# Twelve tiles of the normalised input turned by DMA transposes, with the 1 MB loads issued at other moments

**Profile.** One profiled execution on the slowest core, in us unless ns is written; L12 is line 12 of the kernel. 1 busy time (PEld: TensorE's weight loads), 2 busy tenths in 40 slices (PEclk: granted clock), 3 DMA queues, 4 the chain that ended last, 5 costly groups with the idle time before them and its releaser, 6 DMA issues.

```text
span 1381.5 us, 22105 instructions
## 1 busy us (share of the span) xinstructions
PE 1357.0 (98%) x7463; PEld 667.0 (48%) x7463; DVE 966.0 (70%) x2686; ACT 860.1 (62%) x2063; POOL 339.3 (25%) x305
## 2 busy tenths in 40 slices
PE   5999999999999999999999999999999999999998
PEld 2554445554444444444444444444444444445443
DVE  7678633334777777877769777777777777777674
ACT  4562535555766767666666667666667676767673
POOL 2155613321062303530216203241303030303000
PEclk9999999999999999999999999999999999999999
DMA  7885356651668565865657554657454555555557
GB/s 228 270 288 183 100 163 211 204 171 48 129 132 169 103 125 118 162 137 96 137 98 175 102 123 92 152 100 153 93 122 92 122 101 129 100 122 97 103 106 198
DMA packets 396112, 191.79 MB, mean 139 GB/s; under 512 B 337185, under 2 KB 353569, under 8 KB 395873
## 3 DMA queue, kind: packets, MB, share of 16 engines
q1 hardware_dynamic: 390320, 171.76, 54.1%
q0 software_dynamic: 5680, 18.62, 5.1%
HBM read 71.06 MB, written 35.39 MB: 77 GB/s over the span
## 4 chain that ended last, share of the span: by engine, by line
PE 91%; DVE 4%; DMA 3%; ACT 1%; issue 0%; SPq 0%; DVEq 0%
PE gen L1257 31%; PE sco L1257 23%; PE outb L1257 15%; PE att L1257 14%; PE sco L1286 4%; DMA low_half<-low_half 2%; PE gen L1286 1%; DVE high_half L1173 1%; DVE low_half L1213 1%; PE att L1346 1%; ACT high_half L773 1%; DMA yrows<-high_half 1%; PE att L1302 0%; PE outb L1346 0%; DVE bn L866 0%
## 5 line engine op out<-in xcount | busy, mean ns | idle before, releaser
L773 ACT ACTIVATE high_half<-high_half,negmax,score_scale 128x160 f32<-128x160 f32 (+15 forms) x512 | 307.6, 602 | 222.8 <-DVE negmax L1179 222.2
L1173 DVE CUSTOM_DVE_ANT_0 high_half<-sco,causal 128x160 f32<-128x160 f32 (+15 forms) x512 | 197.7, 438 | 236.2 <-PE sco L1257 236.2
L801 ACT ACTIVATE low_half<-high_half,rinv 128x160 f16<-128x160 f32 (+15 forms) x512 | 224.2, 510 | 59.7 <-DVE rinv L1222 57.5
L511 POOL TENSOR_SCALAR high_half<-high_half,cscale 128x512 f32<-128x512 f32 x64 | 100.8, 1574 | 640.5 <-ACT high_half L745 339.9
L1213 DVE SCALAR_TENSOR_TENSOR low_half<-high_half,rinv,low_half 128x160 f16<-128x160 f32 (+15 forms) x512 | 254.6, 558 | 2.1 <-ACT low_half L801 2.1
L1257 PE MATMUL gen<-xt,high_half 128*128 128x512 f16 x1116 | 255.9, 379 | 0.0
L1257 PE MATMUL gen<-high_half,low_half 128*128 128x512 f16 x1020 | 233.9, 379 | 0.0
L1257 PE MATMUL att<-low_half,high_half 128*128 128x512 f16 x960 | 228.1, 379 | 3.5 <-DMA low_half<-low_half 3.5
L1257 PE MATMUL sco<-high_half,low_half 128*128 128x32 f16 (+15 forms) x1536 | 200.7, 279 | 1.0 <-DVE rowmax L1173 1.0
L1257 PEld LDWEIGHTS gen<-xt,high_half 128*128 128x128 f16 x1116 | 108.1, 98 | 118.8
L1257 PEld LDWEIGHTS gen<-high_half,low_half 128*128 128x128 f16 x1020 | 99.8, 98 | 120.4
(11 more groups left out here) (152 smaller groups left out, 1375.5 us busy)
## 6 DMA issues: line engine op xcount, KB each, us to landing
yrows<-high_half SPq DMA_DIRECT2D x39, 256.0 KB, 2.9
vrows<-high_half SPq DMA_DIRECT2D x32, 256.0 KB, 3.5
krows<-high_half SPq DMA_DIRECT2D x32, 256.0 KB, 2.2
high_half<-in_L_attn_w_q_dram SPq DMA_DIRECT2D x8, 1024.0 KB, 6.2
high_half<-krows SPq DMA_DIRECT2D x32, 256.0 KB, 3.2
high_half<-vrows SPq DMA_DIRECT2D x32, 256.0 KB, 3.5
high_half<-in_L_attn_w_o_dram SPq DMA_DIRECT2D x8, 1024.0 KB, 6.2
low_half<-in_L_ffn_W_e_dram SPq DMA_DIRECT2D x6, 1024.0 KB, 7.9
```

The lines of the kernel that those rows point to most:

```text
L511: pool.tensor_scalar(src, src, cscale[:, col:col + 1], None, ALU.mult).then_inc(pool_chain, 1)
L773: last = act.activation(row, row, ACT.Exp, bias=negmax[:, i, c:c + 1], scale=score_scale[:, (it // B) % 2:(it // B) % 2 + 1], accum_out=ro ...
L801: last = act.activation(ps_split[i][:, HI, c, 0:w], pr[i][:, at:at + w], ACT.Copy, scale=rinv[:, i, c:c + 1])
L1173: ins = dve.tensor_tensor_reduce(pr[i][:, a:a + w], sco[score_bank(f)][:, at:at + w], causal[:, S - w:S], 1.0, LOWEST, ALU.add, ALU.max, r ...
```

**Old kernel.**

| | before |
|---|---|
| median of 3 runs | 1385.75 us (1385.39 to 1392.34) |
| profiled execution, its own time | 1383.34 us |
| its span | 1381.5 us |
| TensorE busy | 1357.0 us (98%) |
| VectorE busy | 966.0 us (70%) |
| ScalarE busy | 860.1 us (62%) |
| DMA queue of SyncE: packets, MB, share of 16 engines | 390320, 171.76, 54.1% |
| chain that ended last: TensorE, VectorE, DMA, ScalarE | 91%, 4%, 3%, 1% |

**Computes.**

```python
xn = _layernorm(x, axis=-1)
x = x + _L0_attn_ref(xn, L0_attn_w_q, L0_attn_w_k, L0_attn_w_v, L0_attn_w_o) + _L0_ffn_ref(xn, L0_ffn_W_gate, L0_ffn_b_gate, L0_ffn_W_e, L0_ffn_b_e)
# attention
q = (hidden_states @ w_q).reshape(B, S, Hkv, g, D)
k = (hidden_states @ w_k).reshape(B, S, Hkv, D)
v = (hidden_states @ w_v).reshape(B, S, Hkv, D)
...
# experts
logits = x @ W_gate + b_gate
_, top_idx = jax.lax.top_k(logits, TOP_K)
y_all = jax.nn.relu(jnp.einsum('bsd,edh->bseh', x, W_e) + b_e)
y = jnp.take_along_axis(y_all, top_idx[..., None], axis=2)
return y.mean(axis=2)
```

**Patch.**

- Tiles 4 to 15 are no longer turned by `turn_x` and copied by `copy_xt`. SyncE issues a DMA transpose from `xs` to `xt` as soon as `low(t)` is done, at the fill of `low(t)` (f = 4 to 7, 12 to 15, 20 to 23), on the same queue as all stores and loads, and stores the tile's rows right behind it. Tiles 0 to 3 are turned as before.
- What reads `xt`, and what reuses `xs`, waits for these transposes.
- The 1 MB loads are issued at other fills: the second key weights at f = 0 (before 2), the second value weights at 8 (before 7), the last batch of x at 9 (before 4), six expert loads at 10, 11, 16, 17, 18, 19 (before 12, 14, 16, 18, 20, 22), and expert 7 at 24 (before 10).

```diff
+        xt_turned = [sem(f"xt_turned{i}") for i in range(QT)]
...
-        HI_AT, LOW_AT, TURN_AT, COPY_AT, ROW_AT = ({f: t for b in range(1, B) for f, t in tile_at(first, b).items()}
-                                                  for first in (3, 4, 5, 6, 5))
+        HI_AT, LOW_AT = ({f: t for b in range(1, B) for f, t in tile_at(first, b).items()} for first in (3, 4))
...
             for f in range(FILLS_KV):
                 store_kv(f)
-                if f in ROW_AT:
-                    store_rows(ROW_AT[f])
-                if f == 2:
+                if f in LOW_AT:
+                    t = LOW_AT[f]
+                    sp.wait_ge(xlo_done, t + 1)
+                    sp.dma_start(xt[:, :, :, t * P:(t + 1) * P].rearrange("p s k c -> p (s k) c"),
+                                 xs[:, t % 4].rearrange("p s d -> p (s d)"),
+                                 transpose=True).then_inc(xt_turned[t % QT], 16)
+                    store_rows(t)
+                if f == 0:
                     load_kv(3)
-                if f == 4:
-                    load_x(3)
-                if f == 7:
+                if f == 8:
                     sp.wait_ge(wkv_ready[0], 4)
                     load_kv(2)
-                if f == 10:
+                if f == 9:
+                    load_x(3)
+                if f in (10, 11, 16, 17, 18, 19):
+                    load_expert((10, 11, 16, 17, 18, 19).index(f))
+                if f == 24:
                     sp.wait_ge(wkv_ready[0], 8)
                     load_expert(7)
-                if f in (12, 14, 16, 18, 20, 22):
-                    load_expert((f - 12) // 2)
...
-                    act.wait_ge(xt_filled, t - 3)
+                    if t < 2 * QT:
+                        act.wait_ge(xt_filled, t - QT + 1)
+                    else:
+                        act.wait_ge(xt_turned[t % QT], 16 * (t // QT - 1))
...
-                    act.wait_ge(xt_filled, NT)
+                    for i in range(QT):
+                        act.wait_ge(xt_turned[i], 16 * (B - 1))
...
-                if f in COPY_AT:
-                    copy_xt(COPY_AT[f])
...
+            def tile_ready(t):
+                if t < QT:
+                    pe.wait_ge(xt_done, t + 1)
+                else:
+                    pe.wait_ge(xt_turned[t % QT], 16 * (t // QT))
+
             def fill_kv(f):
                 half, b, is_v, j = kv_fill(f)
                 if f >= KVB:
                     pe.wait_ge(kv_ready, f - KVB + 1)
                 if half == 0:
-                    pe.wait_ge(xt_done, QT * b + (j + 1 if is_v else QT))
+                    for t in range(j, j + 1) if is_v else range(QT):
+                        tile_ready(b * QT + t)
...
             def gate(t):
-                pe.wait_ge(xt_done, t + 1)
+                tile_ready(t)
...
-                if f in TURN_AT:
-                    turn_x(TURN_AT[f])
```

More of the change, by code:

```diff
@@ L1316, in fill_ranks @@
                 pe.wait_ge(chosen_done, 1)
-                pe.wait_ge(xt_done, NT)
+                pe.wait_ge(xt_done, QT)
                 pe.wait_ge(consts, CONSTS)
```

**Estimate beforehand.** TensorE was taken as the limit in the changed stretch, with the replacement work on the DMA queue. From 1385.75 us, 5.3 us of turns came off and 5 us of waits were added: 1385.5 us, range 1380.5 to 1392.

**Effect.** Run time went up by 0.51%.

| | before | after |
|---|---|---|
| median | 1384.94 us (1383.59 to 1392.34, 10 runs) | 1391.39 us (1386.10 to 1400.55, 10 runs) |
| ratio after/before, 95% interval | | 1.0051, 1.0028 to 1.0074 |
| profiled execution, its time / its span | 1383.34 / 1381.5 us | 1388.33 / 1386.5 us |
| granted TensorE clock over a run | 1.0, and 0.999 in 3 of the 23 runs of this kernel beside the first four experiments | 0.994 to 0.999, mean of ten 0.9974 |

The change made the kernel slower by half a per cent, and its runs spread over 14 us.

A forecast was written before the change was run, and what follows sets the result against it.

The forecast's parts named there:

- The saving: K/V stage: twelve turns of 0.44 us leave TensorE, 5.3 us in all; ScalarE's copies are off the path.
- the sum: Whole kernel: 1385.75 us, less 5.3 for the turns, plus 5 for waits, gives 1385.5 us.
- The first group in time, the later ones behind a backlog: Transposes on the DMA queue: later groups begin behind 4 to 5 us of transfers; TensorE waits 0, 2 and 3 us.
- The price of a wait: TensorE's waits for the three groups' first tiles enter the total as 5 us, with no further term.
- The bad case: DMA queue never catches up: 14 us of stalls less 5.3 give 1394 us; chance of slower 0.13.

The follow-up runs named there:

- the first four experiments: Kernel before, loads moved alone: 1384.11 us; changed kernel, loads put back: 1405.16; changed kernel, one load less ahead of two groups: 1387.35; kernel before, two waits added: 1390.63.

**Why the prediction was wrong.**

**The outcome and its cause.** The changed kernel took 1391.39 us, 0.51% (0.28 to 0.74%) more than before, where no change that matters was predicted: 1385.5 us, and 0.13 for slower by over 0.5%. The main cause is that the transposes by DMA land late, behind the 1 MB loads that the same 16 DMA engines are still moving. TensorE stands still for 6.4 us at two products, and its clock falls to half behind the second of these waits. With one 1 MB load less ahead of each of the two late groups the waits in the trace fell from 6.1 to 0.7 us and the time to 1387.35 us; with six 1 MB loads cut to a quarter there were no waits for transposes. With the loads moved alone the kernel took 1384.11 us against 1385.39, so their new moments cost nothing while TensorE turns the tiles.

**The saving (right for the stage, not for the kernel).** Twelve turns of 0.44 us were to give 5.3 us of TensorE's time, and ScalarE's copies nothing. From tile 4's low half to the matmuls of the ranks the kernel before takes 80.2 us, and 75.1 us with the transposes and only a quarter of six 1 MB loads: 5.1 us. But the sum carried these 5.3 us to the end of the kernel, and there the run with quarter loads took 1385.53 us, 1.0002 of before: 4.3 us went to the write that stands in for the missing parts, ahead of the stretch, and 3.7 us in the stages behind it.

**The first group in time, the later ones behind a backlog (right in kind).** The prediction gave the three groups of four transposes waits of 0, 2 and 3 us, by adding up 1 MB loads of 3.3 us and stores of 0.8 us against TensorE's 12 us. TensorE stood still for 0, 3.0 and 3.4 us: 6.4 us instead of 5. The transpose of tile 8 was issued at 59.19 and its product began at 67.86. The backlog and not the busy share decides: with one load less ahead of each late group the DMA share was 1.11 and 1.10 in the two windows from 60 to 100 us, as in the changed kernel, and the waits were gone but for 0.7 us. One item was too small: a transpose was put at 1.2 us of all 16 engines, and with the twelve on a queue of their own that queue shows 1.5% of 1392.8 us, 1.7 us each.

**The price of a wait (the step that failed).** The sum had one term against the saving, +5 us, which counted a wait at its idle time. The standstill alone was 6.4 us, and the falls of the clock behind waits, which the sum put at nothing, came on top: about 10 us where it had 5. In the trace 36 matmuls behind the 3.4 us standstill took 9.62 us instead of 7.93, at a granted clock of 0.50 from 94 to 96 us: 1.7 us more. A second fall, at 220 us in the expert stage behind waits of 1.11 and 0.75 us, cost 1.7 us again (12 matmuls in 4.45 us instead of 2.75). The ten runs of the changed kernel show a mean clock of 0.9974 where the kernel before with the loads moved alone shows 1.0 in all ten; 0.26% of 1391 us is an estimated 3.6 us for falls in the typical run. So the terms are -5.3 (turns), +6.4 (standstill) and about +3.6 (clock), 4.7 us together of the 6.5 between the medians; the remaining 2 us were not found; the runs shown further on point to small waits of the later stages. Not every wait here was followed by a fall: the 3.0 us one at 64.85 us was not. And idle time is too low a price even without a fall: two standstills of 2.5 us together, put into the kernel before, made it 5.2 us slower (1390.63 us against 1385.39) at a clock of 0.999 to 1.0. The Trainium skill (TensorE: Matmul & The Clock Gate, Part 1) has an idle TensorE throttled from 2.4 to 1.2 GHz; the 0.50 behind the 3.4 us wait agrees.

**The bad case (right in direction, too far).** Slower was to come from a queue that never catches up, 14 us of stalls and 1394 us (the 3 us that it called spare in the stage were not taken off the 14). The queue did catch up: SyncE needed 3.57 us to issue the first transpose of the second group and 1.30 for the third. But the case deserved more than 0.13, since it needed only half of these stalls once the clock is counted; single runs reached 1400.55 us. The kernel with the transposes and the loads at their old moments comes close to it in stalls and goes beyond it in time: 13.1 us of waits, a clock of 0.993 to 0.994, 1405.16 us.

**Why the kernel gains nothing even where the transposes are in time.** With one load less ahead of each late group the kernel was 1387.35 us, 1.0018 of before (1.0007 to 1.0028), where a saving was left to see. Its trace shows two reasons. The first is VectorE: in the kernel before it ends the choice of experts at 115.4 us and TensorE takes it up at 115.84. TensorE can use the 5.3 us only if the expert loads also land sooner, and two of them had been put off to let the transposes through: VectorE waited 4.07 us for one, and TensorE 2.7 us for VectorE. The second is larger: TensorE still began that work 2.1 us earlier than in the kernel before, and the span came out 1.3 us longer, so 3.4 us were lost in the expert and attention stages behind it. With quarter loads, where no load was late, these stages took 3.7 us more than before.

**What stays open.** With two short standstills of 1.1 and 1.4 us put into the kernel before, it took 1390.63 us, 1.0035 of before, and its trace was 6.8 us longer, though the clock stayed at 1.0 in it. The stage itself ended 2.8 us later; the other 4 us are mostly waits of about 1 us for VectorE, spread over the later stages. In the traces of the other variants too, in which the K/V stage ended sooner or later than before, the stages behind it are 2.7 us or more longer; with only the loads moved it ended at the same time, and they are 0.6 us longer. The trace of the changed kernel is the exception: 2.0 us longer, of which the second fall is 1.7. A shift of the K/V stage seems to change how the later transfers, VectorE and GpSimd meet. Each kernel has one trace, which meeting costs what was not separated, and the price of one fall of the clock was read from traces, not isolated by a run.

**What to carry to other kernels.**

Work taken off a full TensorE and given to DMA engines that are 93 to 97% busy is not off the path: add up the bytes in flight ahead of each transfer against the time until its reader, and let the sum include the transfer's neighbours, whichever queue they are on. The busy share does not answer this: at the same share of 1.1 the transposes came 6.1 us late in one kernel and 0.7 us in another. Price a wait of TensorE at its idle time, allow for a fall of the clock behind it, and treat a forecast gain of 0.4% that rests on 1 to 2 us of slack as no gain. Before moving loads away from such a moment, look who needs them next; here that was VectorE, with 0.4 us to spare. And follow a saving to the end of the kernel: of 5.1 us saved in the first stage, 1.4 us were left behind the last.

**What the runs showed of the hardware that was not expected.**

- A transpose of 256 KB by DMA landed in 3.1 to 3.2 us at best, in 8.6 us with four 1 MB loads ahead, and in 10.1 us from a queue of its own with the same four loads ahead. Its issue took SyncE 1.3 us at its shortest, and 3.6 to 3.8 us for the first behind the four loads.
- In the changed kernel TensorE's clock fell to 0.50 behind a standstill of 3.4 us and behind two waits of 1.11 and 0.75 us close together, and not behind one of 3.0 us; each of these two falls cost 1.7 us. In the other kernels it fell in or behind waits of 2.9, 3.1, 3.9, 4.4 and 5.9 us, at a cost of 1.7 to 2.7 us each, and not behind 1.1 and 1.4 us put in by hand.
- In the kernel before, the first product, at 16.93 us, took 5.08 us instead of 2.75, although the profile gives the granted clock there as 1.00. At the start of a trace the durations of the matmuls say more than that column.
- A write of 6 MB of SBUF by GpSimd took 10.3 us, and beside it VectorE came 3.1 us late for TensorE.
